# Moving the rounding and low part of three half pieces of a weight lookup to GpSimd, with a new order of leaves, one silu and a turn's first gate products

### What does this kernel compute?

```python
def _bi_wkv(r, k, v, w, u, time_emb):      # used twice, with other w and u
    tf = sigmoid(sum(time_emb, -1)); decay = exp(-exp(w)) * (0.5 + 0.5 * tf)
    ek = exp(min(k, 30)); ekv = ek * v
    # forward and backward scans a = a * decay + ekv, b = b * decay + ek over T
    num = nf + nb - ekv + exp(min(u + k, 30)) * v
    den = df + db - ek + exp(min(u + k, 30))
    return sigmoid(r) * (num / max(den, 1e-8)) * (0.8 + 0.2 * tf)

def _ghost_linear(x, idx, lut):            # lut has 16 values
    return einsum('bsh,oh->bso', x, lut[idx])

# B = 4, T = 512, C = 512, experts 64, hidden width 1376
x = x + router_mix(_bi_wkv(x, ...))        # top 8 of 64, weights and biases summed
z = _bi_wkv(x, ...)
h = silu(_ghost_linear(z, gate_idx, lut)) * _ghost_linear(z, up_idx, lut)
return x + _ghost_linear(h, down_idx, lut)
```

### What was edited?

POOL rounds and subtracts pieces 0 to 11 instead of 0 to 8, so three of the four half pieces more; the last half piece is still rounded by ScalarE and subtracted by VectorE. POOL's first cap of the rounds comes ahead of piece 11. ScalarE writes the even leaves of the first half ahead of the odd ones for pieces 10 and 11, and the silu of chunk 8 comes behind the leaves of piece 10. In the first gate product of turns 1 to 3 the eight products of `xh` come ahead of the four of `xl`, and wait for `x_hi`.

```diff
@@ ScalarE
                 both = pair_blocks(ring, p, g)
+                if p in (FULL + 1, FULL + 2) and g == 0:
+                    odds = (0, 1)
                 for odd in odds:
...
             def high(p):
                 act.wait_ge(weight_full, p + 1)
-                if p >= FULL:
-                    act.wait_ge(weight_lo, FULL)
+                act.wait_ge(weight_lo, p)
...
-                if 1 <= p <= J0:
+                if 1 <= p < J0:
                     silu_early(p - 1)
                 if p + 1 < NP:
                     leaves(p + 1, 1, (0,))
                 else:
                     silu_of(J0)
-                if p >= FULL:
+                if p == J0:
+                    silu_early(p - 1)
+                if p == NP - 1:
                     high(p)
@@ POOL
             def weight_low(p):
+                j, cols = columns_of(p)
                 pool.wait_ge(weight_hi, p + 1)
-                pool.wait_ge(masks_ready, 3 * (p + 2))
-                G.tensor_tensor(wl[p], pair_blocks(ring, p, 0)[0][:, 0, :], wh[p].bitcast(F32),
+                G.tensor_tensor(wl[j][:, cols], pair_blocks(ring, p, 0)[0][:, 0, :], wh[j][:, cols].bitcast(F32),
                                 ALU.subtract).then_inc(weight_lo, 1)
             def weight_high(p):
+                j, cols = columns_of(p)
                 pool.wait_ge(weight_full, p + 1)
-                pool.wait_ge(masks_ready, 3 * (p + 2))
-                G.tensor_copy(wh[p], pair_blocks(ring, p, 0)[0][:, 0, :]).then_inc(weight_hi, 1)
+                if p == last_piece(j):
+                    pool.wait_ge(masks_ready, 3 * min(j + 2, FJ))
+                if p == FULL:
+                    pool.wait_ge(weight_lo, FULL)
+                G.tensor_copy(wh[j][:, cols], pair_blocks(ring, p, 0)[0][:, 0, :]).then_inc(weight_hi, 1)
 
             begin_round(pool, "pool", 1)
-            for p in range(FULL):
+            for p in range(NP - 1):
+                if p == NP - 2:
+                    cap(0)
                 weight_high(p)
                 weight_low(p)
-            cap(0)
             low(0)
@@ TensorE
             def into_hidden(j, off, out):
                 turn, at = divmod(j, FJ)
-                for c in range(CC):
-                    if turn >= 1 and at == 0 and off == 0:
+                first = turn >= 1 and at == 0 and off == 0
+                order = sorted(((c, n) for c in range(CC) for n in range(3)), key=lambda cn: (first and cn[1] == 2, cn))
+                for c, n in order:
+                    if first and n == 0:
+                        pe.wait_ge(S["x_hi"], CC * (turn - 1) + c + 1)
+                    if first and n == 2:
                         pe.wait_ge(S[f"x_lo{c}"], turn)
                     a = slice(off + c * P, off + (c + 1) * P)
-                    for n, (w, m) in enumerate(((wh, xh), (wl, xh), (wh, xl))):
-                        ins = nc.tensor.matmul(out, w[at][:, a], m[:, c, :], start=c == 0 and n == 0,
-                                               stop=c == CC - 1 and n == 2)
+                    w, m = ((wh, xh), (wl, xh), (wh, xl))[n]
+                    ins = nc.tensor.matmul(out, w[at][:, a], m[:, c, :], start=(c, n) == order[0],
+                                           stop=(c, n) == order[-1])
@@ VectorE
                 select(p, 0)
-                if p >= FULL + 1:
-                    low(p - 1)
                 select(p, 1)
```

### What did one profiled run look like?

The page is one execution under the profiler, slowest core; times in us unless marked ns, Lnnn a source line. Parts: engine busy times, 40 slices in busy tenths (PEclk is TensorE's granted clock), DMA queues, the critical chain, the costliest instruction groups (busy, mean ns, idle before and its releaser), DMA issues.

```text
span 642.0 us, 6218 instructions
## 1 busy us (share of the span) xinstructions
PE 557.3 (87%) x2030; PEld 375.3 (58%) x2030; DVE 517.5 (81%) x601; ACT 396.7 (62%) x485; POOL 304.1 (47%) x209
## 2 busy tenths in 40 slices
PE   4888998941598988988599998959999998999998
PEld 2343434311465555555488886647788766788886
DVE  6999999889999999989796799798989988311112
ACT  6567557969988988595576675376586547111110
POOL 5895786443333333330386685665888464000000
PEclk9998998975798998999699999998999999999999
DMA  8000000020000000000401100242220011500001
GB/s 273 33 2 1 31 34 2 0 78 13 13 13 12 13 12 22 3 17 17 148 27 72 49 18 17 66 131 83 82 66 18 17 66 54 176 1 1 0 1 65
DMA packets 16384, 28.04 MB, mean 44 GB/s; under 512 B 2464, under 2 KB 4000, under 8 KB 16352
## 3 DMA queue, kind: packets, MB, share of 16 engines
q1 hardware_dynamic: 16352, 27.65, 13.0%
HBM read 19.25 MB, written 8.39 MB: 43 GB/s over the span
## 4 chain that ended last, share of the span: by engine, by line
PE 28%; DVE 24%; issue 14%; POOL 7%; ACT 4%; DVEq 0%; ACTq 0%; POOLq 0%
PE ps_u L1173 10%; PE ps_d L1214 9%; DVE ring L1410 9%; PE ps_g L1173 9%; DVE ring L1446 3%; POOL packed L1092 2%; DVE s_rounds L1300 2%; POOL packed L1096 1%; POOL km_rounds L1080 1%; ACT ring L706 1%; DVE s_rounds L1291 1%; DVE packed L687 1%; DVE ps_u L1282 1%; ACT L910 1%; DVE act_h L1422 1%
## 5 line engine op out<-in xcount | busy, mean ns | idle before, releaser
L706 ACT ACTIVATE ring<-packed,lut_in,lut_d 128x1536 f32<-128x1536 uint8 (+1 forms) x104 | 144.2, 1460 | 21.3 <-DVE ring L1410 21.3
L1173 PE MATMUL ps_g<-xh,wh 128*128 128x512 f32 x144 | 62.0, 430 | 47.3 <-POOL wl L1129 38.4
L1410 DVE COPY_PREDICATED ring<-ps_b,ring 128x3072 f32<-128x3072 uint8 (+1 forms) x26 | 79.3, 3097 | 0.8 <-PEq L223 0.8
L1282 DVE TENSOR_TENSOR ps_u<-act_h,ps_u 128x512 f32<-128x512 f32 x35 | 24.2, 690 | 68.8 <-PE ps_u L1173 68.6
L949 ACT ACTIVATE hh<-ps_u 128x512 fp32r<-128x512 f32 x35 | 20.9, 598 | 83.0 <-DVE ps_u L1282 83.0
L1173 PEld LDWEIGHTS ps_g<-xh,wh 128*128 128x128 f32 x144 | 28.9, 201 | 62.8 <-POOL wl L1129 45.1
L910 ACT ACT_TABLE_LOAD x48 | 61.6, 1283 | 0.9
L1173 PE MATMUL ps_g<-xh,wl 128*128 128x512 f32 x144 | 59.9, 416 | 0.0
L1173 PE MATMUL ps_g<-xl,wh 128*128 128x512 f32 x144 | 59.9, 416 | 0.0
L1173 PE MATMUL ps_u<-xh,wh 128*128 128x512 f32 x144 | 57.9, 402 | 1.2 <-DVE hl L1287 1.2
L1173 PE MATMUL ps_u<-xh,wl 128*128 128x512 f32 x144 | 57.1, 397 | 0.0
(11 more groups left out here) (239 smaller groups left out, 1412.8 us busy)
## 6 DMA issues: line engine op xcount, KB each, us to landing
kb_rounds<-in_k SPq DMA_DIRECT2D x16, 256.0 KB, 2.6
packed<-in_idx SPq DMA_DIRECT2D x11, 192.0 KB, 2.3
kb_first<-in_k SPq DMA_DIRECT2D x8, 256.0 KB, 4.4
xb_first<-in_x SPq DMA_DIRECT2D x8, 256.0 KB, 4.9
base_rounds<-in_x SPq DMA_DIRECT2D x8, 256.0 KB, 3.1
xs_rounds<-x_scratch SPq DMA_DIRECT2D x8, 256.0 KB, 2.9
y<-xs_rounds SPq DMA_DIRECT2D x8, 256.0 KB, 2.1
xs_rounds<-in_x SPq DMA_DIRECT2D x8, 256.0 KB, 2.9
```

The costliest lines, as they stand in the source:

```text
L706: return nc.scalar.activation(dst, bit0, ACT.Identity, bias=v["lut_in"][:, 2 * n:2 * n + 1], scale=v["lut_d"][:, n:n + 1])
L1173: ins = nc.tensor.matmul(out, w[at][:, a], m[:, c, :], start=c == 0 and n == 0, stop=c == CC - 1 and n == 2)
L1282: V.tensor_tensor(ps_u[:, :], act_h, ps_u[:, :], ALU.mult).then_inc(S["h_full"], 1)
L1410: V.copy_predicated(even, mask[:, None, :].to_broadcast([P, 2, mask.shape[1]]), odd).then_inc(pairs_done, 1)
```

### What were the times without the change?

| | before |
|---|---|
| median of 3 runs | 643.95 us (643.33 to 644.95) |
| profiled execution, its own time | 643.83 us |
| its span in the profile | 642.0 us |
| PE busy | 557.3 us (87%) |
| DVE busy | 517.5 us (81%) |
| ACT busy | 396.7 us (62%) |
| POOL busy | 304.1 us (47%) |
| mean granted TensorE clock | 0.952 |

### Faster or slower?

About level: a run takes 0.4% less time than it did.

| | before | after |
|---|---|---|
| median of 7 runs | 643.96 us (643.33 to 646.18) | 642.10 us (641.19 to 643.67) |
| span of the profiled execution | 642.0 us | 639.8 us |
| PE / DVE busy | 557.3 / 517.5 us | 558.4 / 516.4 us |
| ACT / POOL busy | 396.7 / 304.1 us | 394.5 / 311.2 us |

The ratio is 0.996 (95% interval 0.9946 to 0.9975): 0.4% faster, about 2 us. That lies at the upper end of the predicted range of 637.2 to 642.0 us: by the ratio the time is 0.996 x 643.95 = 641.4 us, and the median itself, 642.10 us, is 0.1 us above it. 4.1 us less were forecast, 1.9 us less were measured.

What follows compares the result with a forecast made beforehand. The prediction took VectorE's chain at the end of the lookup, with TensorE waiting behind it, as the bound: 643.95 - 3.9 (lookup) - 0.2 (gate order) = 639.8 us, range 637.2 to 642.0 us.

Steps and rivals of the forecast that it cites:

- The lookup: End of the lookup on VectorE: 5.3 us saved, 1.4 us given back to waits for ScalarE, so 3.9 us earlier.
- POOL has the time: End of the lookup: a half piece costs nearly idle POOL 2.45 us, matrices are ready in time, POOL off the path.
- The strongest way to a slower kernel: POOL's subtractions hold up VectorE's all-SBUF operations, and the clock stays lower longer at the turns: about 645 us; slower 0.03.
- The new order of a turn's first gate products: High parts run in TensorE's 6.69 us wait; the gate's end moves at most 0.8 us, counted as 0.2 us gained.
- The idle stretch behind the lookup: TensorE's wait shrinks from 7.14 to about 4.6 us; the clock still drops, otherwise some 2.5 us more gained.

### Why was the prediction right in its direction and too large in its size?

- **The lookup: right.** The step was that VectorE loses three low parts of 0.95 us and 2.45 us of waits, gets back some 1.4 us because ScalarE becomes the limit, and so ends 3.9 us earlier. It ended 4.1 us earlier (302.58 against 306.67 us), with waits of 0.87 us for the last leaves and 1.35 us for the last rounding; the latter was 0.91 us before, so 0.87 + 0.44 = 1.31 us stand for the 1.4 us. With POOL's share alone, leaves and silu in their old order, it ended 3.7 us earlier, and the kernel took 641.06 us against 644.43 us: POOL's share is where the gain comes from. The new order of leaves and silu gave 0.4 us more at the end of the lookup, and none of it was left in turn 2: its first product starts at 429.72 us with it and at 429.71 us without it, both with the old gate order there.
- **POOL has the time: right.** A half piece takes POOL 2.65 us, estimated 2.45 us. The strongest way to a slower kernel, POOL's subtractions holding up VectorE's selects, did not happen in the lookup: the selects of fours of the last three pieces take 1.88 to 1.96 us. That is luck of the timing, since none of them met a subtraction of POOL (one ends at 288.25 us, the next select of fours starts at 289.67 us). The same hold-up did come in turn 1 (below).
- **The new order of a turn's first gate products: wrong, in sign.** It was counted as a gain of 0.2 us, with a slow stretch named that may take it back, since high parts run while TensorE would wait 6.69 us for the first low part. It costs: put alone on the kernel before, it made it 0.21% slower (645.83 against 644.29 us, interval of the ratio 0.09 to 0.34%). This is the main cause of the gain being half of what was forecast. Six products do run early in turn 2, at the high clock, and the gate product ends about 0.4 us sooner. But the clock falls all the same in the 4.71 us of waiting that are left, and it comes back only about 6 us after work resumes at 431.89 us. In the old order nine slow gate products run while TensorE would have to wait for the fourth chunk's low part anyway, so their slowness is hidden, and the up product behind runs at 2.4 GHz in 2.80 us. In the new order little of the gate product is left when TensorE resumes, and the up product meets the lower clock: 4.28 us. 1.48 us lost less 0.4 us gained is 1.1 us. A part of it is that the clock comes back 6.2 us after the restart, not 4.8 us as with the old order: with products 0.43 us apart at the lower clock and 0.23 us at the higher, these 1.4 us are about 0.6 of the 1.48 us, an estimate. Why it comes back later stays open, but in a trace where it came back after 5.8 us the up product still took 4.10 us. A lower clock for longer at the turns was named as part of the strongest way to a slower kernel, and that part came true. From the restart behind the lookup to the end the kernel with the new order takes 331.3 us and with the old one 330.0 us; with the old order in all turns it took 640.51 us, in turn 2 alone 641.37 us. Both traces are 330.0 us from the restart to the end, so turns 1 and 3 show no cost.
- **The idle stretch behind the lookup: right in size, and its effect was not foreseen.** It shrank from 7.14 to 4.43 us (4.6 forecast), and the clock still fell, as forecast. It came back about 3 us after the restart instead of about 6, so the down product behind ended over 1 us ahead of the shift. TensorE gained nothing by it, since VectorE's chain decides when the next up product starts: TensorE waited 1.59 us at 320.16 us. It did bring the loss of the next point.
- **A loss that was not foreseen: about 0.5 us in turn 1.** The high parts of turn 1's input wait for an up product of TensorE; with the clock back early, ScalarE started them 4.55 us behind the restart instead of 5.50 us (313.01 - 308.46 against 318.05 - 312.55). So POOL started its subtraction 0.04 us ahead of VectorE (314.24 against 314.28 us), and two subtractions of VectorE took 3.51 us, where before they took 0.69 us alone and 1.36 us beside POOL's. In a trace with the clock back as early where VectorE happened to be 0.03 us ahead of POOL they took 2.40 us. In the three traces where POOL was ahead TensorE's up product at about 405 us lies 97.1 to 97.2 us behind the restart, in the three with ScalarE's later start 96.6 us. With all four on VectorE the four took 2.81 us and that distance is 96.8 us; yet the kernel took 642.82 us and was not faster, so what this is worth at the end is not shown.

In sum, by the traces: 4.1 us from the lookup, less about 1.3 us for the gate order, less about 0.5 us in turn 1, is 2.3 us; the spans differ by 2.2 us and the medians by 1.9 us. That the range still held, by the ratio, owes something to its width: one of the two gains summed was a loss, and the meeting in turn 1 was not in the sum. Not settled are the later return of the clock, and why the kernel without POOL's subtractions in turn 1 is not faster.

### What carries over to other kernels?

Work moved into a wait of TensorE is worth only what it takes off the path behind the wait; if the clock falls in the rest of the wait, work left for after it pays the lower clock in full, where before that price was hidden under the wait. So ask which products will run in the microseconds after the restart and whether something else holds them up anyway. Moving rounding from a full VectorE to an idle POOL paid nearly as counted, once the new limit (here ScalarE's leaves and a silu in front of the last rounding) was put into the sum.

### What did the runs show of the hardware?

- The same restart behind the same wait of 4.43 us met the lower clock for different times: about 3 us after the restart at 308.46 us in the kernel after, over 5 us (from 308.53 to past 313.79 us) in the one with turn 1's low parts on VectorE. The Trainium skill, "TensorE: Matmul & The Clock Gate", section "What's actually happening", says that the activity window runs freely, so that one kernel has a different number of slow matmuls from run to run. These two traces agree; the returns in turn 2 with the old gate order do not vary, 4.8 us after the restart in all four traces.
- Three products at 429.59 us, with gaps of 0.47 and 1.03 us among those that followed, did not bring the clock back sooner: it returned at 438.3 us, against 438.1 us with no product between 427.2 and 431.89 us.
- A subtraction of VectorE that starts behind one of POOL waits for it: two took 3.51 us behind POOL's by 0.04 us, 2.40 us when VectorE was 0.03 us ahead, and four without POOL's took 2.81 us. The Trainium skill, "GPSIMD Engine Reference", section "1. Specifications", names SBUF interfaces shared with VectorE instructions that have two SBUF inputs; the traces agree. The selects whose mask lies in PSUM were not held up: those that started at 285.89 us ran for 3.74 us for two, beside POOL's subtraction at 286.42 us, and single ones before, with POOL idle, took 1.85 to 1.92 us.
